# GpSimd normalises inputs, head outputs and layer inputs behind its own inverse deviations, under a new order of work

## The edit

The subtract-and-multiply of four normalisations (the mLSTM's input, its head outputs, the layers' first input, the shifted rows ahead of each MLP) moves from VectorE to GpSimd, right behind the power that makes the inverse deviation; TensorE and the DMA queue now count two signals, one for each row tile. The two normalisations that VectorE uses itself (the mLSTM's projected output, the final one) stay there. VectorE's stages x_norm, outputs_norm, mlstm_out and shifted_norm are gone. The tables of places and of PSUM banks are new throughout; GpSimd's own first slots are shown, and the rest of the tables is cut.

```diff
 # SLOTS, GpSimd's column (fourth) of the stages that stand first; b = 0, 1, 2, 3
-        "picks": (None, None, None, (  0,), None),
-        "masks": (None, None, None, (  2,), None),
-        "scale_weights": (None, (  4,), None, (  3,), None),
-        "scale_tables": (None, None, None, (  6,), None),
-        "x_stats": (None, None, (  0,   6,   7,   4), (  1,   5,   7,   4), None),
-        "x_norm": (None, None, (  1,   9,  12,   8), None, None),
-        "x_turn": ((  0,  11,  35,  12), (  0,   8,  19,   7), None, None, None),
-        "heads_o": (( 36,  16,  62,  49), ( 20,   9,  31,  25), None, None, None),
+        "picks": (None, None, None, (  0,), None),
+        "masks": (None, None, None, (  2,), None),
+        "scale_weights": (None, (  5,), None, (  4,), None),
+        "scale_tables": (None, None, None, (  7,), None),
+        "x_stats": (None, None, (  0,   3,   7,   6), (  1,   3,   8,   5), None),
+        "x_turn": ((  0,   8,  54,  11), (  0,   4,  26,   7), None, None, None),
+        "heads_o": (( 25,  12,  72,  46), ( 15,   9,  39,  23), None, None, None),
...
@@ -529,7 +525,7 @@
                 def outputs_T(b, l, t):
                     use = claim((b, l, f"outputs{t}"))
                     if t == 0:
-                        pe.wait_ge(hn_ready[b].sem, hn_ready[b].next())
+                        pe.wait_ge(hn_ready[b].sem, hn_ready[b].next(NT))
                     for k in range(4):
                         last = T.transpose(use.tile[:, k * P:(k + 1) * P], hs[b][:, t, k * P:(k + 1) * P], ident[:, :])
                     full(use, to_act, last)
@@ -654,7 +650,7 @@
                     full(o, to_dve, last)
 
                 walk(TENSOR, {
-                    "x_turn": lambda b, l: turn_tile(b, l, nrm[b], nrm_ready[b], nrm_ready[b].next(), "nT"),
+                    "x_turn": lambda b, l: turn_tile(b, l, nrm[b], nrm_ready[b], nrm_ready[b].next(NT), "nT"),
                     "fold_biases": fold_biases,
                     "gates": gate_products,
                     "gate_bias": gates_turned,
@@ -690,7 +686,7 @@
                     "values0": lambda b, l: attention_values(b, l, 0),
                     "values1": lambda b, l: attention_values(b, l, 1),
                     "residual": lambda b, l: from_heads(b, l, wo_sb[:, l - 1, :, :], "residual"),
-                    "mlp_in": lambda b, l: turn_tile(b, l, nrm[b], nrm_ready[b], nrm_ready[b].next(), "nT"),
+                    "mlp_in": lambda b, l: turn_tile(b, l, nrm[b], nrm_ready[b], nrm_ready[b].next(NT), "nT"),
                     "mlp_up0": lambda b, l: mlp_up(b, l, 0),
                     "mlp_up1": lambda b, l: mlp_up(b, l, 1),
                     "mlp_up2": lambda b, l: mlp_up(b, l, 2),
@@ -717,7 +713,7 @@
 
                 def shift_rows(b, l):
 
-                    sp.wait_ge(res_ready[b].sem, res_ready[b].next())
+                    sp.wait_ge(res_ready[b].sem, res_ready[b].next(NT if l == MLSTM else 1))
                     for a, n in ((0, 112), (112, 15)):
                         sp.dma_start(stream[b][a + 1:a + n + 1, :, C:C + D], stream[b][a:a + n, :, 0:D])\
                           .then_inc(rows_moved[b].sem, 16)
@@ -809,8 +805,17 @@
                 def inverse_std(b, l):
                     pool.wait_ge(stats_ready[b].sem, stats_ready[b].next())
                     link(g.tensor_scalar(veps[b][:, :], mv[b][:, :, 1], EPS, None, ALU.add))
-                    g.tensor_tensor(rstd[b][:, :], veps[b][:, :], minus_half[:, :], ALU.pow)\
-                     .then_inc(rstd_ready[b].sem, 1)
+                    return g.tensor_tensor(rstd[b][:, :], veps[b][:, :], minus_half[:, :], ALU.pow)
+
+                def deviation(b, l):
+                    inverse_std(b, l).then_inc(rstd_ready[b].sem, 1)
+
+                def normalise(b, l, dst, src, ready):
+
+                    link(inverse_std(b, l))
+                    for t in range(NT):
+                        g.tensor_scalar(dst[:, t, :], src[:, t, :], mv[b][:, t, 0:1], rstd[b][:, t:t + 1],
+                                        ALU.subtract, ALU.mult).then_inc(ready.sem, 1)
 
                 def mask_decays(b, l, a):
 
@@ -857,12 +862,12 @@
                     "masks": masks,
                     "scale_weights": scale_weights,
                     "scale_tables": scale_tables,
-                    "x_stats": inverse_std,
+                    "x_stats": lambda b, l: normalise(b, l, nrm[b], x_in[b], nrm_ready[b]),
                     "decays0": lambda b, l: mask_decays(b, l, 0),
                     "decays1": lambda b, l: mask_decays(b, l, 4),
-                    "heads_out3": inverse_std,
-                    "mlstm_project": inverse_std,
-                    "mlstm_residual": inverse_std,
+                    "heads_out3": lambda b, l: normalise(b, l, hs[b], hs[b], hn_ready[b]),
+                    "mlstm_project": deviation,
+                    "mlstm_residual": lambda b, l: normalise(b, l, straight[b], x_in[b], res_ready[b]),
                     "query0": lambda b, l: rotate(b, l, 0, 0),
                     "key0": lambda b, l: rotate(b, l, 0, 1),
                     "norms0": lambda b, l: scale_rotated(b, l, 0),
@@ -871,8 +876,8 @@
                     "norms1": lambda b, l: scale_rotated(b, l, 1),
                     "scaled0": lambda b, l: scale_probs(b, l, 0),
                     "scaled1": lambda b, l: scale_probs(b, l, 1),
-                    "shifted": inverse_std,
-                    "final_stats": inverse_std,
+                    "shifted": lambda b, l: normalise(b, l, nrm[b], shifted[b], nrm_ready[b]),
+                    "final_stats": deviation,
                 })
 
             @block.scalar
@@ -1077,19 +1082,14 @@
                     dve.wait_ge(v_step.sem, v_step.seen)
                     dve.sem_inc(stats_ready[b].sem, 1)
 
-                def normalise(b, dst, src, ready=None):
+                def normalise(b, dst, src):
 
                     dve.wait_ge(rstd_ready[b].sem, rstd_ready[b].next())
                     for t in range(NT):
-                        ins = V.tensor_scalar(dst[:, t, :], src[:, t, :], mv[b][:, t, 0:1], rstd[b][:, t:t + 1],
-                                              ALU.subtract, ALU.mult)
-                        if ready is None:
-                            ins.then_inc(v_step.sem, 1)
-                            v_step.next()
-                    if ready is None:
-                        dve.wait_ge(v_step.sem, v_step.seen)
-                    else:
-                        ins.then_inc(ready.sem, 1)
+                        V.tensor_scalar(dst[:, t, :], src[:, t, :], mv[b][:, t, 0:1], rstd[b][:, t:t + 1],
+                                        ALU.subtract, ALU.mult).then_inc(v_step.sem, 1)
+                        v_step.next()
+                    dve.wait_ge(v_step.sem, v_step.seen)
 
                 def zeros_and_ones():
                     V.memset(minus_half[:, :], -0.5)
@@ -1286,7 +1286,6 @@
                 zeros_and_ones()
                 walk(VECTOR, {
                     "x_stats": x_stats,
-                    "x_norm": lambda b, l: normalise(b, nrm[b], x_in[b], nrm_ready[b]),
                     "split_biases": split_biases,
                     "fold_biases": fold_biases,
                     "gates": gates,
@@ -1299,10 +1298,8 @@
                     "heads_out1": lambda b, l: head_outputs(b, l, 0, 1),
                     "heads_out2": lambda b, l: head_outputs(b, l, 1, 0),
                     "heads_out3": last_head_outputs,
-                    "outputs_norm": lambda b, l: normalise(b, hs[b], hs[b], hn_ready[b]),
                     "mlstm_project": project_out,
                     "mlstm_residual": mlstm_residual,
-                    "mlstm_out": lambda b, l: normalise(b, straight[b], x_in[b], res_ready[b]),
                     "query0": lambda b, l: rotary_product(b, l, 0, 0),
                     "key0": lambda b, l: rotary_product(b, l, 0, 1),
                     "query1": lambda b, l: rotary_product(b, l, 1, 0),
@@ -1317,7 +1314,6 @@
                     "inverse1": lambda b, l: invert_sums(b, l, 1),
                     "residual": attention_residual,
                     "shifted": stats_of_shifted,
-                    "shifted_norm": lambda b, l: normalise(b, nrm[b], shifted[b], nrm_ready[b]),
                     "mlp_up0": lambda b, l: hidden(b, l, 0),
                     "mlp_up1": lambda b, l: hidden(b, l, 1),
                     "mlp_up2": lambda b, l: hidden(b, l, 2),
```

More of the change, by code:

```diff
@@ L44 @@
         "masks": (None, None, None, (  2,), None),
-        "scale_weights": (None, (  4,), None, (  3,), None),
-        "scale_tables": (None, None, None, (  6,), None),
-        "split_biases": (None, None, (  2,), None, None),
-        "fold_biases": ((  8,), None, ( 11,), None, None),
+        "scale_weights": (None, (  5,), None, (  4,), None),
+        "scale_tables": (None, None, None, (  7,), None),
```

(62 more changed lines are left out.)

## The program it belongs to

```python
x = x + layernorm(mlstm(layernorm(x)))          # q, k, v, gates, 8 heads of 64; head outputs are normalised, then W_out
x = x + layernorm(ffn(layernorm(x)))

def ffn(x):                                      # 2 layers, in windows of 64 positions
    for l in range(2):
        h = shift_token(x)                       # the second half of the channels moves one row down
        q, k, v = split(h @ wqkv[l])
        q, k = rotary_xpos(l2norm(q) * qs, l2norm(k) * ks)
        x = x + local_attention(q, k, v) @ wo[l]
        h = shift_token(x)
        h = (h - mean(h)) / sqrt(var(h) + 1e-5) * lg + lb
        a, g = split(h @ w1[l] + b1[l])
        x = x + (a * gelu(g)) @ w2[l] + b2[l]
    return x

def layernorm(x):
    return (x - mean(x)) / sqrt(var(x) + 1e-5)
```

## Baseline

| | |
|---|---|
| time, median of 3 | 296.48 us (294.11 to 296.87) |
| the profiled execution | 294.68 us; span 291.8 us on its slowest core, 288.6 to 291.8 over the cores |
| granted TensorE clock, mean of a core | 0.981 to 0.995 |
| busy | TensorE 251.4 us (86%), VectorE 216.3 (74%), ScalarE 189.0 (65%), GpSimd 151.8 (52%) |
| chain that ended last, by engine | VectorE 36%, TensorE 26%, issue 9%, ScalarE 9%, DMA 8%, GpSimd 5% |

### Its profile

The page is one execution under the profiler, slowest core; times in us unless marked ns, Lnnn a source line. Parts: engine busy times, 40 slices in busy tenths (PEclk is TensorE's granted clock), DMA queues, the critical chain, the costliest instruction groups (busy, mean ns, idle before and its releaser), DMA issues.

```text
span 291.8 us, 6761 instructions; the slowest of 8 cores (288.6 to 291.8 us)
## 1 busy us (share of the span) xinstructions
PE 251.4 (86%) x2476; PEld 186.0 (64%) x2480; DVE 216.3 (74%) x498; ACT 189.0 (65%) x573; POOL 151.8 (52%) x176
## 2 busy tenths in 40 slices
PE   0797999988999949987879999979999898996991
PEld 0475668666856416466766886658657767796791
DVE  2858659889889988999877655988588376644665
ACT  1174595512492456897966989578989997882240
POOL 7448031301154485689765823758876768632212
PEclk9997999999999999999999999999999999998897
DMA  6980000000000002010000110200130000020101
GB/s 105 333 277 37 0 1 2 2 0 3 2 0 18 3 1 65 19 38 0 2 20 1 30 29 0 54 2 0 28 70 0 11 0 11 3 53 3 28 1 54
DMA packets 9859, 9.55 MB, mean 33 GB/s; under 512 B 5729, under 2 KB 7777, under 8 KB 9698
## 3 DMA queue, kind: packets, MB, share of 16 engines
q1 hardware_dynamic: 9538, 8.57, 11.7%
q10 hardware_dynamic: 288, 0.56, 0.5%
HBM read 5.45 MB, written 0.52 MB: 20 GB/s over the span
## 4 chain that ended last, share of the span: by engine, by line
DVE 36%; PE 26%; issue 9%; ACT 9%; DMA 8%; SPq 6%; POOL 5%; DVEq 1%; POOLq 0%; ACTq 0%
DVE prod L1223 8%; PE bank L557 5%; DMA work<-rotary_in 4%; ACT work L992 4%; DVE stats L1071 3%; DMA stream<-stream 3%; SPq L722 3%; PE bank L463 3%; DVE qT L1195 2%; DVE nrm L1084 2%; PE bank L622 2%; DVE nbias L1236 2%; PE bank L623 2%; PE bank L492 2%; PE bank L634 2%
## 5 line engine op out<-in xcount | busy, mean ns | idle before, releaser
L835 POOL TENSOR_TENSOR rotr<-prod 128x512 f32<-128x512 f32 x32 | 41.0, 1280 | 21.6 <-DVEq L1230 13.7
L557 PE MATMUL bank<-wqkv_sb,sT 128*128 128x512 f32 x96 | 46.3, 606 | 4.7 <-DVEq L1229 3.5
L992 ACT ACTIVATE work<-bank,nbias 128x128 f32<-128x128 f32 x128 | 45.2, 393 | 4.9 <-DVE nbias L1236 4.9
L1223 DVE TENSOR_TENSOR prod<-bank,rot 128x1024 f32<-128x1024 f32 x32 | 39.0, 1220 | 6.6 <-ACT sqr L964 3.2
L850 POOL TENSOR_TENSOR work<-work,rden 128x512 f32<-128x512 f32 x32 | 33.0, 1054 | 16.3 <-DVE rden L1249 16.1
L811 POOL TENSOR_SCALAR veps<-mv 128x2 f32<-128x2 f32 x28 | 6.1, 218 | 61.7 <-DVEq L1078 61.4
L842 POOL TENSOR_TENSOR rotr<-rotr,rs 128x1024 f32<-128x1024 f32 x16 | 30.4, 1901 | 4.5 <-ACT rs L975 2.9
L557 PEld LDWEIGHTS bank<-wqkv_sb,sT 128*128 128x128 f32 x96 | 16.5, 190 | 22.6 <-issue 10.9
L992 ACT ACTIVATION_READ_ACCUMULATOR work<-bank,nbias 128x1 f32 x128 | 29.9, 233 | 0.0
L1236 DVE TENSOR_REDUCE nbias<-bank 128x4 f32<-128x512 f32 x32 | 20.6, 678 | 6.5 <-PE bank L588 5.9
L812 POOL TENSOR_TENSOR rstd<-veps,minus_half 128x2 f32<-128x2 f32 x28 | 19.9, 712 | 2.3
(11 more groups left out here) (141 smaller groups left out, 626.7 us busy)
## 6 DMA issues: line engine op xcount, KB each, us to landing
work<-v SPq DMA_DIRECT2D x16, 128.0 KB, 2.3
wqkv_sb<-wqkv_in SPq DMA_DIRECT2D x1, 1536.0 KB, 12.3
stream<-stream SPq DMA_DIRECT2D x16, 56.0 KB, 2.1
work<-w_in SPq DMA_DIRECT2D x1, 682.0 KB, 8.2
x_in<-x SPq DMA_DIRECT2D x4, 128.0 KB, 8.9
mw<-mlstm_w_in ACTq DMA_DIRECT2D x1, 512.0 KB, 8.7
mw<-mlstm_w_in SPq DMA_DIRECT2D x1, 512.0 KB, 8.1
wo_sb<-wo_in SPq DMA_DIRECT2D x1, 512.0 KB, 11.0
```

What stands on the lines that cost most here:

```text
L557: T.matmul(use.tile[:, :], sT[b][:, t * P:(t + 1) * P], wqkv_sb[:, l - 1, w * HD:(w + 1) * HD], start=True, stop=True))
L835: link(g.tensor_tensor(added, straight_on, crossed[:, :, ::-1, :], ALU.add))
L992: ins = A.activation(probs[b][t][:, h, :], use.tile[:, j * P:(j + 1) * P], ACT.Exp, bias=nbias[b][:, t, h:h + 1], accum_out=rsum[b][:, t, ...
L1223: V.tensor_tensor(prod[w][:, :, :, :], src, tab, ALU.mult).then_inc(v_step.sem, 1)
```

## Forecast, written ahead of the run

Bounds: at the start, TensorE idle 8.6 us behind GpSimd's list; later VectorE, with 36% of the chain. Gains of 4 to 5 us and 3 us net, about 7.5 us, gave 289.0 us, range 281.5 to 297.0.

## On the chip

Run time went up by 2.6%.

The changed kernel takes 303.64 us (302.05 to 304.15) against 295.67 us for the kernel before: the ratio is 1.0264, with a 95% interval of 1.0196 to 1.0331. It is slower by about 8 us, where faster was forecast. The profiled cores span 297.7 to 301.8 us, against 288.6 to 291.8 before.

The account below looks back on a forecast made before the run.

Parts of the forecast that it names:

- The mis-sized term: what GpSimd pays: Four moved normalisations: 32 tiles at 0.35 us and 8 at about 0.8 us, 17.6 us on GpSimd against 20.0 from VectorE.
- Where a normalisation lies on the chain, its length hardly changes.: Moved normalisations on the chain: length nearly unchanged on GpSimd, and one hop between engines goes away.
- The gain at the start: Kernel start: second sequence served before weight scaling fills some 6 of TensorE's 8.6 us idle; 4 to 5 us gained.
- The gain from a freed VectorE: Later stages: other VectorE work starts earlier, 7 us at best, 3 us net after GpSimd's load delays attention-layer work.
- The other side: Both layers: normalisation awaiting late statistics stalls rotations, starves TensorE; last stages pack worse; about 301 us; slower by over 1%: 0.12.

## Review

### Why the prediction was wrong

**The main cause.** The change is slower because the subtract-and-multiply takes GpSimd 2.3 to 3.8 times as long as VectorE: 798 ns against 342 for 128 columns at the medians, and 2077 ns against 544 for 512; in all, 42.4 us against 20.0. With a plain copy in its place, in the same lists and with the same waits, the kernel took 289.1 us instead of 303.64; the kernel before took 295.67. With the places and banks of the kernel before, the same exchange was worth 22.4 us (315.94 against 293.5), so the new order of work is not the cause.

**The mis-sized term: what GpSimd pays.** The prediction put 32 tiles of 128 columns at 0.35 us each and 8 tiles of 512 at 0.8 us, 17.6 us in all. It interpolated between other instructions: an addition of a constant to 2 columns (218 ns) and a select on 512 columns (652 ns). A subtract-and-multiply with two per-partition scalars belongs to another price: from 128 to 512 columns it grows by (2077 - 798) / 384 = 3.3 ns a column, where the copy grows by (649 - 291) / 384 = 0.9. The whole came to 42.4 us. The Trainium skill's page "GPSIMD Engine Reference", section "Engine selection", calls one-input work on GpSimd "roughly line-rate". The copy is near that (649 ns for 512 columns, where VectorE's subtract-and-multiply took 544), but this instruction, which has one tile as input too, does not, and the measurement decides.

**"Where a normalisation lies on the chain, its length hardly changes."** The prediction held that a normalisation takes about as long on GpSimd as it did on VectorE. This failed for the same reason. Behind the power the changed kernel's chain has 4.35 us for two tiles of head outputs, where the chain before has about 1.0. The delay is not all: with each tile signalled after a copy, and GpSimd kept busy for the rest of the time on a tile that nobody reads, the kernel took 296.4 us. Of the 14.5 us between the changed kernel and the one with copies, roughly 6 us is GpSimd coming late to its other work (VectorE waits 6.2 us for rotary buffers that GpSimd frees, against 1.3 with the copies), and roughly 9 us the tile coming late, neither known closer than some 2 us. With the head outputs alone copied the kernel took 296.5 us, so about 8 us hang on eight instructions. A part of the loss shows as TensorE's clock: for the same matmuls it was busy for 254.8 us at a mean granted clock of 0.959 in the changed kernel, and for 248.7 us at 0.986 with the copies.

**The gain at the start.** The prediction counted 4 to 5 us from GpSimd serving the second sequence before it scales the weights, because it read TensorE's wait of 8.6 us as one for the second sequence's input, held up by GpSimd's scaling of weights. It was TensorE's very first wait, from zero, for the first sequence. TensorE's timeline before (start, length, and idle before):

```profile
8.62 0.66 PE L428 MATMUL bank<-ident,nrm 128*128 128x128 f32 x2 [8.62 <-DVE nrm L1084]
...
10.82 3.78 PE L451 MATMUL bank<-nT,mw 128*128 128x256 f32 x8
14.40 2.56 PE L463 MATMUL bank<-mw,nT 128*128 128x512 f32 x4
```

and after:

```profile
9.68 0.66 PE L424 MATMUL bank<-ident,nrm 128*128 128x128 f32 x2 [9.68 <-POOL nrm L817]
...
11.88 4.82 PE L447 MATMUL bank<-nT,mw 128*128 128x256 f32 x16
...
20.71 0.41 PE L424 MATMUL bank<-ident,nrm 128*128 128x128 f32 x2 [0.99 <-POOL nrm L817]
```

No place in GpSimd's list could fill the first wait, and it grew by 1.1 us. The second input did come before the weights, but at 20.71 us instead of 27.96: its statistics stand in VectorE's list behind the biases, which wait 4.7 us for their load and end at 14 us, and behind the first gates. That column was in the tables and was not read. In the first 30 us TensorE was busy for 18.6 us, against 18.9 before, at a mean clock of 0.94 in both: the 4 to 5 us did not come.

**The gain from a freed VectorE.** The 3 us counted net for VectorE's lighter load were about right as the gain of a move that is cheap for GpSimd: with copies in the old order the kernel took 293.5 us against 295.85. The new order added some 4 us to that. It is not the start gain as the prediction had it, since TensorE's first wait is 8.6 us with the copies too; where it comes from no run shows. That the kernel with copies ended at 289.1 us, where 289.0 was forecast, is in part chance: one term was a misreading, and a gain of another kind filled its place.

**The other side.** The prediction named one way to a slower time, about 301 us: rotations standing behind a normalisation that waits for late statistics. The number came near, the way did not: GpSimd's idle time before its inverse deviations fell from 61.7 to 41.2 us. Rotations did come late in part, but for the instruction's own length and not for a wait. What stays open is the part of the new order by itself: with VectorE normalising in it the kernel took 318.6 us, with TensorE waiting 23.3 us for normalised tiles, but VectorE's places in that run were chosen by hand and not tuned, so it does not tell what the new order would give a VectorE that normalises.

### What to carry to other kernels

Before work moves between engines, find its price for the very form of the instruction (operation, scalar operands, columns) on the new engine; rows of other operations at the same size misled by a factor of 2.4 in all here, and by more for wide tiles. Look for where TensorE waits for the moved instruction: here eight long ones were the difference between a loss of 8 us and the time of the kernel before. When a waits table shows one long wait, look at the timeline for when it was and for which tile before giving it a cause, and read every engine's list that the tile passes through.

### What the runs showed of the hardware

- On GpSimd a subtract-and-multiply with two per-partition scalars took 798 ns for 128x128 float32 and 2077 ns for 128x512; a copy of the same tiles took 291 and 649 ns. GpSimd's multiplication of 128x512 by broadcast row factors, a second input, took 1048 ns, half of the form with one input and two scalars.
- On GpSimd the instruction's time varied little: 792 to 803 ns over the 16 instances ahead of the MLPs. On VectorE the same work on the same rows had ranged from 333 to 1415 ns; why is not shown.
- In the profiled executions the cores' mean granted TensorE clock was 0.959 to 0.976 in the changed kernel, where TensorE of the slowest core stood idle for 47 us of its span, 0.981 to 0.995 in the kernel before (40 us idle) and 0.975 to 0.991 with the copies (39 us idle).
